# Another order of one slot's work, and another place in SBUF for two of the weights

### What does this kernel compute?

```python
def reference(x, adj, Wq, bq, Wk, bk, Wv, bv, Wf, bf):          # names shortened
    q = _heads(x @ Wq + bq)                                      # x: (128, 128, 384)
    k = _heads(x @ Wk + bk)
    v = _heads(x @ Wv + bv)
    scores = jnp.einsum('bhqd,bhkd->bhqk', q, k) / np.sqrt(64)
    bias = jnp.where(adj, 0.0, -9000000000000000.0)[:, None]
    probs = jax.nn.softmax(scores + bias, axis=-1)
    ctx = jnp.einsum('bhqk,bhkd->bhqd', probs, v)
    y = x + ctx_rows @ Wf + bf                                   # ctx back to (128, 128, 384)
    return (y - mean(y)) / jnp.sqrt(var(y) + 1e-05)
```

### Which lines change?

In each slot TensorE runs the context first, then the scores, the three groups of queries and keys without a break, the projection and the values. Before, it ran scores, two groups of queries and keys, context, the third group, values and projection. The other three engines get the same steps in another order. Two unused tiles are put around the high and low parts of the values' and the output's weights, so that these four tiles lie 64 bytes further on against the queries' and keys' weights; the tiles behind them move by 256 bytes in all. The steps at both ends of the kernel are as before.

```diff
--- before.py
+++ after.py
@@ -98,8 +98,12 @@
 
         stages = {w: sb(f"stage_{w}", [128, CH, HID]) for w in "qkvf"}
         stage = {w: stages[w][:] for w in "qkvf"}
-        w_hi = {w: sb(f"w{w}_hi", [128, CH, HID], F32R) for w in "qkvf"}
-        w_lo = {w: sb(f"w{w}_lo", [128, CH, HID], F32R) for w in "qkvf"}
+        w_hi = {w: sb(f"w{w}_hi", [128, CH, HID], F32R) for w in "qk"}
+        w_lo = {w: sb(f"w{w}_lo", [128, CH, HID], F32R) for w in "qk"}
+        sb("space_before_w", [128, 16])
+        w_hi.update({w: sb(f"w{w}_hi", [128, CH, HID], F32R) for w in "vf"})
+        w_lo.update({w: sb(f"w{w}_lo", [128, CH, HID], F32R) for w in "vf"})
+        sb("space_behind_w", [128, 48])
         b_col = {w: sb(f"b{w}_col", [128, CH]) for w in "qkv"}
         bf_row = sb("bf_row", [128, HID])
 
@@ -344,16 +348,16 @@
                 nc.gpsimd.tensor_tensor(p, p, r, ALU.mult).then_inc(probs_done, 1)
 
             def slot(s):
-                if s.has(1):
-                    edges(s)
-                if s.has(4):
-                    xt_low(s)
                 if s.has(0):
                     x_and_bias(s)
                 if s.before().has(-2):
                     pt_low(s.before())
                 if s.before().has(-4):
                     spread(s.before())
+                if s.has(1):
+                    edges(s)
+                if s.has(4):
+                    xt_low(s)
                 if s.has(0):
                     normalised(s)
 
@@ -447,25 +451,24 @@
                                      bias=shift[:, h:h + 1]).then_inc(normed_done, 1)
 
             def slot(s):
+                if s.before().has(-3):
+                    ctx_high(s.before())
                 if s.has(4):
                     xt_high(s)
                 if s.before().has(-2):
                     pt_high(s.before())
-                if s.has(0):
-                    exps(s, 0)
                 if s.qk():
                     qk_high(s, 1)
                     qk_high(s, 0)
-                if s.before().has(-3):
-                    ctx_high(s.before())
+                if s.has(0):
+                    exps(s, 0)
                 if s.qk():
                     qk_high(s, 2)
                 if s.has(0):
                     exps(s, 1)
+                    exps(s, 2)
                 if s.has(1):
                     v_high(s)
-                if s.has(0):
-                    exps(s, 2)
                 if s.before().has(-4):
                     norm(s.before())
 
@@ -617,31 +620,30 @@
             def slot(s):
                 if s.before().has(-4):
                     residual(s.before())
-                if s.has(5):
-                    x_turned(s)
+                    statistics(s.before())
+                if s.before().has(-3):
+                    ctx_low(s.before())
                 if s.has(0):
                     masked_max(s, 0)
                     masked_max(s, 1)
-                if s.has(-1):
-                    probs_turned(s)
-                if s.before().has(-4):
-                    statistics(s.before())
-                if s.qk():
-                    qk_low(s, 1)
                 if s.before().has(-4):
                     mean_and_var(s.before())
-                if s.qk():
-                    qk_low(s, 0)
-                if s.before().has(-3):
-                    ctx_low(s.before())
                 if s.has(0):
                     masked_max(s, 2)
                 if s.qk():
+                    qk_low(s, 1)
+                if s.has(5):
+                    x_turned(s)
+                if s.qk():
+                    qk_low(s, 0)
+                if s.has(-1):
+                    probs_turned(s)
+                if s.qk():
                     qk_low(s, 2)
+                if s.has(0):
+                    inverse_sums(s)
                 if s.has(1):
                     v_low(s)
-                if s.has(0):
-                    inverse_sums(s)
 
             for s in SLOTS:
                 if s.n == -3:
@@ -795,19 +797,18 @@
                                          for c in range(CH)]).then_inc(proj_done, 1)
 
             def slot(s):
+                if s.before().has(-3):
+                    context(s.before())
                 if s.has(0):
                     scores(s)
                 if s.qk():
                     qk_products(s, 1)
                     qk_products(s, 0)
+                    qk_products(s, 2)
                 if s.before().has(-3):
-                    context(s.before())
-                if s.qk():
-                    qk_products(s, 2)
+                    projection(s.before())
                 if s.has(1):
                     values(s)
-                if s.before().has(-3):
-                    projection(s.before())
 
             pe.wait_ge(keys_zeroed, 1)
             for s in SLOTS:
```

### What does the profiler show before the change?

How to read it: one execution, slowest core, us unless ns; L and a number is a source line. 1 busy time by engine, 2 the same in 40 slices (tenths; PEclk the granted TensorE clock), 3 DMA queues, 4 the chain that set the end, 5 groups by cost and what they waited for, 6 DMA issues and landing times.

```text
span 1109.1 us, 26079 instructions
## 1 busy us (share of the span) xinstructions
PE 1079.1 (97%) x8082; PEld 1075.3 (97%) x8082; DVE 1000.5 (90%) x3287; ACT 980.7 (88%) x2885; POOL 849.0 (77%) x1027
## 2 busy tenths in 40 slices
PE   3899999999999999999999999999999999999997
PEld 3899999999999999999999999999999999999996
DVE  6799999999999999999999999999999999999987
ACT  4689899899899899999999999999998998998986
POOL 2477877877877887887887788778778778778776
PEclk9999999999999999999999999999999999999999
DMA  9266555556555556564655554655555655555442
GB/s 209 74 173 175 174 163 160 167 168 174 164 177 155 165 174 177 162 181 146 174 174 169 164 173 154 178 169 168 168 161 163 179 168 174 160 159 174 143 132 86
DMA packets 216827, 180.99 MB, mean 163 GB/s; under 512 B 101616, under 2 KB 200560, under 8 KB 216688
## 3 DMA queue, kind: packets, MB, share of 16 engines
q1 hardware_dynamic: 215344, 179.12, 55.4%
q10 hardware_dynamic: 1344, 0.20, 0.2%
HBM read 104.53 MB, written 74.71 MB: 162 GB/s over the span
## 4 chain that ended last, share of the span: by engine, by line
POOL 67%; issue 28%; PE 3%; SPq 1%; DMA 0%; DVE 0%; POOLq 0%; ACT 0%; DVEq 0%
POOL pt_lo L321 20%; POOL xt_lo L305 12%; POOL x_bf L316 11%; POOL probs L344 9%; POOL rstd L332 6%; POOL edge_bias L299 3%; POOL shift L337 3%; POOL var_eps L329 3%; DMA stage_k<-in_L_gnn_Wk_dram 0%; SPq L214 0%; PE b_ps L718 0%; PE b_ps L720 0%; PE b_ps L719 0%; PE ac_ps L718 0%; PE ac_ps L719 0%
## 5 line engine op out<-in xcount | busy, mean ns | idle before, releaser
L344 POOL TENSOR_TENSOR probs<-probs,prob_inv 128x768 f32<-128x768 f32 x128 | 188.7, 1474 | 172.3 <-DVE prob_inv L615 172.3
L405 ACT ACTIVATE probs<-neg_scores,neg_max 128x128 f32<-128x128 f32 x768 | 301.6, 395 | 11.5 <-DVE neg_max L559 7.0
L321 POOL TENSOR_TENSOR pt_lo<-pt,pt_hi 128x768 fp32r<-128x768 f32 x126 | 233.8, 1856 | 0.1
L559 DVE CUSTOM_DVE_ANT_0 neg_scores<-sc_ps,edge_bias 128x128 f32<-128x128 f32 x768 | 178.9, 281 | 5.4 <-PE sc_ps L720 1.3
L305 POOL TENSOR_TENSOR xt_lo<-xt,xt_hi 128x384 fp32r<-128x384 f32 x128 | 132.8, 1037 | 31.2 <-ACT xt_hi L392 21.3
L592 DVE SCALAR_TENSOR_TENSOR k_lo<-ac_ps,bk_col,k_hi 64x256 fp32r<-64x256 f32 x256 | 123.7, 483 | 33.3 <-ACT k_hi L423 31.2
L423 ACT ACTIVATE k_hi<-ac_ps,bk_col 64x256 fp32r<-64x256 f32 x256 | 120.5, 471 | 33.9 <-PE ac_ps L720 28.4
L603 DVE TENSOR_TENSOR ctx_lo<-pc_ps,ctx_hi 64x384 fp32r<-64x384 f32 x250 | 138.8, 555 | 10.5 <-ACT ctx_hi L434 1.0
L405 ACT ACTIVATION_READ_ACCUMULATOR probs<-neg_scores,neg_max 128x1 f32 x768 | 145.0, 189 | 0.0
L434 ACT CAST ctx_hi<-pc_ps 64x384 fp32r<-64x384 f32 x250 | 118.7, 475 | 26.5 <-PE pc_ps L720 21.0
L316 POOL TENSOR_TENSOR x_bf<-x_in,out_bias 128x384 f32<-128x384 f32 x128 | 131.5, 1027 | 2.1 <-DVE resid L539 1.3
(11 more groups left out here) (104 smaller groups left out, 3925.2 us busy)
## 6 DMA issues: line engine op xcount, KB each, us to landing
moved<-turned SPq DMA_DIRECT2D x126, 384.0 KB, 2.3
pt<-moved SPq DMA_DIRECT2D x504, 96.0 KB, 2.2
x_quad<-in_x_dram SPq DMA_DIRECT2D x128, 192.0 KB, 3.9
x_in<-in_x_dram SPq DMA_DIRECT2D x128, 192.0 KB, 2.6
out_dram<-normed SPq DMA_DIRECT2D x128, 192.0 KB, 2.3
adj_in<-in_adj_dram SPq DMA_DIRECT2D x128, 16.0 KB, 2.3
stage_q<-in_L_gnn_Wq_dram SPq DMA_DIRECT2D x4, 144.0 KB, 3.6
stage_k<-in_L_gnn_Wk_dram SPq DMA_DIRECT2D x4, 144.0 KB, 5.0
```

Of the source, the lines that this page charges most:

```text
L321: nc.gpsimd.tensor_tensor(pt_lo[:, r, :].rearrange("k (h a j) -> k h a j", h=HEADS, a=QUADS), pt[:, at, :].rearrange("k (a h j) -> k h a j ...
L344: nc.gpsimd.tensor_tensor(p, p, r, ALU.mult).then_inc(probs_done, 1)
L405: last = nc.scalar.activation(probs[:, s.half(0), cols], neg_scores[:, cols], ACT.Exp, scale=-1.0, bias=neg_max[:, s.half(0), h:h + 1], ac ...
L559: last = nc.vector.tensor_tensor_reduce(out=neg_scores[:, cols], in0=sc_ps[:, cols], in1=edge_bias[:, s.half(0), :], scale=-1.0, scalar=FL ...
```

### How fast was the old version?

| what | before |
|---|---|
| median time | 1110.92 us (1110.41 to 1110.99, 3 runs) |
| the profiled execution | 1110.87 us, its span 1109.1 us |
| TensorE busy | 1079.1 us (97%), 8082 matmuls |
| VectorE, ScalarE, GpSimd busy | 1000.5, 980.7, 849.0 us |
| granted TensorE clock, mean of the core | 0.999 |
| TensorE busy from 100 to 600 us | 500.00 of 500 us, 3771 matmuls |
| TensorE busy from 600 to 1050 us | 450.00 of 450 us, 3391 matmuls |
| TensorE busy from 0 to 20 us and from 1090 to 1109 us | 1.77 us and 12.91 us |
| slot shown below: last `k_lo` on VectorE | starts at 508.63 us and takes 0.98 us |
| slot shown below: `pt_lo` on GpSimd | starts at 505.75 us and takes 1.86 us |

### What happened to the run time?

Slower: a run takes 0.78% more time than it did.

With the change the kernel takes 1119.38 us (median of 4 runs, 1119.08 to 1120.17) against 1110.95 us for the kernel before (4 runs, 1110.41 to 1111.25). The ratio is 1.0078, with a 95% interval of 1.0064 to 1.0092: 8.4 us slower, with 1099 us forecast.

The account below looks back on a forecast made before the run. TensorE, busy without a gap from 100 to 1050 us, was taken to bound the kernel. From 1110.9 us, 13 us less for the quicker pace and 1 us more for waits gave 1099 us, range 1084 to 1123 us.

Parts of the forecast that it names:

- What bounds the kernel: Steady part, 100 to 1050 us: TensorE busy without a gap, so only matmul start distances or a new wait move it.
- The quicker pace seems to start in the context and to last until the 384-column matmuls: In each slot before: context and third group, 18 matmuls, at 114 ns each, against 118 ns for the 27 ahead.
- with the context first, scores and two groups would inherit it: In each slot, 27 matmuls of scores and two groups gain 4 to 5 ns each, 0.11 to 0.13 us a slot.
- The row that I took for proof: Near the end, scores directly behind the context: nine matmuls in 1.02 us, 113 ns each.
- For the shifted weights I have no row, and I put them at zero: Shift of the weights' tiles: no row to judge by, zero effect taken as the likeliest.
- the rival below: Context does not switch the pace: all 45 matmuls at 118 ns, 0.07 us a slot more, 1123 us with waits; slower 0.28.
- The gain of the orders, 13 us: Steady part: 0.10 us net a slot from the quicker pace, over about 125 slots, 13 us less.
- Waits: TensorE's waits for the keys' low part: loosened by the new order, tightened by VectorE's longer list; 1 us more counted.

### Why was the prediction wrong?

**The main cause.** TensorE's stream of 256-column matmuls runs here at one of two paces, 118 or 113 ns from start to start, and stays at one until something switches it. Before, it switched to 113 ns in every slot at the context behind the second group of queries and keys, and 18 matmuls had it. After, all 45 run at 118 ns, 77 ns more a slot; the 384-column groups give 17 ns back, and the slot grows from 8.367 to 8.427 us. Over 121 steady slots that is 7.3 us of the measured 8.4; the rest lies at the two ends. Neither half of the change does this: the orders alone took 1112.6 us (ratio 1.0011), the shifted weights alone 1109.1 us (0.9979). Together they took 1119.4 us. In the new order the context stands directly behind the values. There it starts the quick pace in every second slot while the values' weights lie in their old place, and in no slot once they are shifted. With the values' weights alone shifted under the new order no group was quick and the kernel took 1124.9 us; with all four tiles of values' and output's weights back in their old place, and the tiles behind them still 256 bytes on, the quick slots were back and it took 1112.6 us.

**What bounds the kernel: right.** The prediction said that TensorE is busy without a gap and that only the distance of matmul starts, or a new wait, can move the steady part. After, it is busy for 500.00 of 500 us again, with 3737 matmuls instead of 3771.

**"The quicker pace seems to start in the context and to last until the 384-column matmuls": half right, and the step that failed.** That later groups inherit the pace is so. With the orders alone, every second slot ran all 45 matmuls in 5.11 us. What failed is "with the context first, scores and two groups would inherit it". It took for granted that the context itself turns quick directly behind 384 columns. In the kernel after it stayed at 118 ns in every slot from 100 to 1050 us, and with the orders alone in every second one. The row that I took for proof, nine scores in 1.02 us behind a context near the end, stands behind a wait of 0.65 us for `pt_lo` ahead of that context. The timeline of TensorE before, the context and the scores (brackets: idle time ahead, and what ended it):

```profile
1083.49 0.35 PE L718 MATMUL ac_ps<-pt_hi,v_hi 128*128 128x256 f32 x1 [0.65 <-POOL pt_lo L321]
...
1084.61 0.28 PE L718 MATMUL sc_ps<-k_hi,q_hi 128*128 128x256 f32 x1
```

The two kernels with the context moved on TensorE alone had a late start in most slots. Behind it 83 of 105 contexts in the one, and all groups of scores in the other, turned quick, so short stops seem to switch the pace too, if not each time. I read the pace behind a wait as that behind a context.

**"For the shifted weights I have no row, and I put them at zero": the second failure.** On the old order the shift made the kernel 2.2 us faster. On the new one it cost 6.8 us (1119.4 less 1112.6). A term without a row was put at zero where it was most of the 8.4 us, through its interaction with the other half. The range held the time only because it took in the rival below; the forecast of 1099 us and the chance of 0.62 for faster rested on this zero too.

**The gain of the orders, 13 us: not there even without the shift.** With the orders alone the 256-column groups of a slot went from 5.222 to 5.209 us on average, 13 ns less where 100 ns were forecast. The 384-column groups, whose pace the prediction left as it was, rose from 3.145 to 3.161 us, 16 ns more, as behind slow groups they are slower too. So the orders alone come out 1.4 us above the kernel before (1112.6 against 1111.2 us in the same comparison), some 0.6 us of it in the steady part and the rest at the two ends, and none of the forecast gain is left.

**Waits: right.** One microsecond was allowed. All waits of TensorE add up to 25.0 us after and 24.6 us before. TensorE's list of waits after has the same few entries as with the orders alone, all at the two ends, and none in the steady part. The new orders of VectorE, ScalarE and GpSimd hold TensorE up nowhere between 65 and 1070 us, where it is busy for all of the 1005 us.

**The other side was named.** "The context does not switch the pace, then all 45 would run at 118 ns, 0.07 us a slot more" is what the trace after shows: 0.077 us was measured. In part this is luck. The rival spoke of the order alone, and with the order alone the context does switch the pace in every second slot; it took the shift, which the rival did not name, to stop it in all. Its price of 1123 us was 4 us too high, since a wait of 0.03 us a slot was added that did not come and the 384-column groups' 0.017 us was not known. It was given 0.28; a pace seen to start in one place only speaks for about even chances.

By the section "Back-to-back issue gap" of the Trainium skill's page "TensorE: Matmul & The Clock Gate", isolated matmuls at the full clock start N/2.4 + 2.5 ns apart. An estimate from that formula is 109 ns for 256 columns and 162.5 ns for 384. This case's trace is above both, at 113 or 118 ns and at 173 to 177 ns with a granted clock of 1.00, so the measured distances are what the sums here go by.

**What stays open.** What the two paces are inside TensorE was not found. It isn't the work of a slot's parity: in the trace of the orders alone the quick slots are those whose first group of queries and keys reads the keys' weights, and in that with the tiles behind the weights moved on by 256 bytes those whose first group reads the queries', at the same total time. A state handed on from slot to slot fits this: a slow slot left the 384-column values at 176.3 ns, and every one of 59 contexts behind such values turned quick, while all 59 behind values at 174.4 ns stayed slow. The pace of the values isn't all of it, as with their weights shifted they took 176.0 ns and no context turned quick. The section "Part 2: What happens when you issue a matmul" of the Trainium skill's page "TensorE: Matmul & The Clock Gate" says that loading the next weights takes no SBUF bandwidth from the running matmul, as TensorE has two read ports. No run here shows which port the 64 bytes act on: the values' weights are the streamed operand, and their place set the pace of the next group. The output's weights alone shifted under the new order was not tried. The edits that shift by 64 bytes also change the order of the weights' tiles, which moves some of them by whole tiles of 4608 bytes a partition, and no run moved them by whole tiles alone. Nor is it shown what the new orders of the other engines have to do with the pace, since TensorE's order changed alone brought new waits.

### What carries over to other kernels?

Where an engine never idles, count its instructions in a fixed stretch and look at the distances of their starts group by group; a different pace for the same shape is a term of the sum that no list of busy times or waits shows. Before moving a group to spread the quick pace, find what starts it in the place where it will stand, in rows without a wait ahead. Time a change of order and a shift of addresses apart as well as together: here the orders singly gave a ratio of 1.0011 and the shift singly 0.9979, and both together 1.0078.

### What did the runs show of the hardware?

- Matmuls of the same shape, on the same tiles, at a granted clock of 1.00, started 113 or 118 ns apart, in runs of up to 45 at one pace. The pace was handed on over groups and over tiles, and in two kernels it changed from slot to slot in strict alternation (57 and 57 slots in 950 us).
- Moving the streamed weights of one group within a partition, by 64 bytes and by whole tiles, changed the pace of the group behind it from 117.6 and 115.1 ns by turns to 117.8 ns throughout, and the time by 1.1% (1112.6 to 1124.9 us). Moving all tiles behind the weights by 256 bytes left the time as it was (1112.62 and 1112.58 us).
- Behind a short wait of TensorE the quick pace often began: with the context moved on TensorE alone, 363 of 525 groups of 256 columns were quick (under 115.5 ns) in one kernel and all 538 in the other, against 228 of 570 before, in kernels that were 7.2% and 5.1% slower.
- Of the eight traces only that of the kernel after has the lower clock level near the start: two groups ran at nearly twice the distance, 0.21 us, behind waits of 1.47 and 0.38 us. The first slot with context and projection ended 1.1 us later than with the orders alone (68.32 against 67.25 us).
